# Two-layer sandwich transformer on 8 cores: bf16 copies of two weight matrices ahead of the kernel's work, and the last residual added on chip instead of by an accumulating store

### What is the reference?

```python
x = L0_attn_x                                     # (16, 2048, 1024) f32
x = x + _layernorm(_L0_attn_ref(_layernorm(x, axis=-1), ...), axis=-1)   # RWKV mixing
x = x + _layernorm(_L0_ffn_ref(_layernorm(x, axis=-1), ...), axis=-1)
x = x + _layernorm(_L1_attn_ref(_layernorm(x, axis=-1), ...), axis=-1)   # causal, 16 heads
x = x + _layernorm(_L1_ffn_ref(_layernorm(x, axis=-1), ...), axis=-1)    # mixture of LoRA
...
def _absmean_core(W):                             # _L0_ffn_ref quantizes W_fc and W_proj
    gamma = jnp.mean(jnp.abs(W)) + EPS
    Ws = W / gamma
    Wq = jnp.sign(Ws) * jnp.minimum(jnp.round(jnp.abs(Ws)), 1.0)
    return (Wq, gamma)
```

### What does the change do?

Two internal DRAM tensors, WfcB16 and WprB16, are filled with bf16 copies of the two weight matrices by two casting DMAs from DRAM to DRAM, issued on the GpSimd queue ahead of everything else in the program. The first pass of the quantization reads these copies, by DMAs of the SyncE queue, where it read the f32 matrices by casting DMAs of the GpSimd queue; the second pass is as before. In phase 4 the store of `x2t` in the middle of a block is removed, and the accumulating store of `fout` at its end is replaced by an addition on VectorE into `x2t` and a plain store of `x2t`.

```diff
--- before.py
+++ after.py
@@ -701,13 +701,13 @@
     P.dma("sync", lambda e: e.dma_start(out=lnb[:, :], in_=lnb_h.ap()),
           reads=[lnb_b], writes=[lnbB], tag="lnb_ld")
 
-    def quant(w_h, w_b, ntiles, cols, dest, destB, pfx):
+    def quant(w_h, w_b, w16_h, w16_b, ntiles, cols, dest, destB, pfx):
         for i in range(ntiles):
             bs, bsB = bstg[i % 2]
-            src = w_h.ap()[128 * i:128 * (i + 1), :]
-            P.dma("gpsimd", lambda e, bs=bs, src=src, cols=cols: e.dma_start(
+            src = w16_h.ap()[128 * i:128 * (i + 1), :]
+            P.dma("sync", lambda e, bs=bs, src=src, cols=cols: e.dma_start(
                     out=bs[:, 0:cols], in_=src),
-                  reads=[w_b], writes=[bsB], tag=f"{pfx}qld{i}")
+                  reads=[w16_b], writes=[bsB], tag=f"{pfx}qld{i}")
             P.op("scalar", lambda e, bs=bs, cols=cols: e.activation(
                     out=bs[:, 0:cols], in_=bs[:, 0:cols], func=AF.Abs),
                  reads=[bsB], writes=[bsB], tag=f"{pfx}qabs{i}")
@@ -752,8 +752,10 @@
                     out=dest[:, i * cols:(i + 1) * cols], in0=qs[:, 0:cols], in1=sgn[:, 0:cols]),
                  reads=[qsB, sgnB], writes=[destB], tag=f"{pfx}tmq{i}")
 
-    quant(wfc_h, wfc_b, EC, HFF, wfq, wfqB, "f")
-    quant(wpr_h, wpr_b, HC, D, wpq, wpqB, "p")
+    wfc16_h, wfc16_b = dram["WfcB16"]
+    wpr16_h, wpr16_b = dram["WprB16"]
+    quant(wfc_h, wfc_b, wfc16_h, wfc16_b, EC, HFF, wfq, wfqB, "f")
+    quant(wpr_h, wpr_b, wpr16_h, wpr16_b, HC, D, wpq, wpqB, "p")
 
     def emit_ln_stats(src_t, srcB, sq_t, sqB_, nchunks, tag):
         srcBl = srcB if isinstance(srcB, list) else [srcB]
@@ -1096,7 +1098,6 @@
     vh_h, vh_b = dram["vh"]
     vh_subs = dram["vh_subs"]
     out_h, out_b = dram["out"]
-    out_subs = dram["out_subs"]
     wo_h, wo_b = dram["woT"]
     bw_h, bw_b = dram["bwT"]
     bb_h, bb_b = dram["bb"]
@@ -1450,10 +1451,6 @@
             ln_apply(aout, aoutB, aout, aoutB, f"{blk}_l2a")
             P.op("vector", lambda e: e.tensor_add(out=x2t[:, :], in0=x2t[:, :], in1=aout[:, :]),
                  reads=[aoutB, x2tB], writes=[x2tB], tag=f"{blk}_rs1")
-            odst = out_h.ap()[s].rearrange("(c p) t -> p c t", p=128)[:, :, qb * QB:(qb + 1) * QB]
-            P.dma("gpsimd", lambda e, d=odst: e.dma_start(
-                    out=d, in_=ap3(x2t, 0, [[EC * QB, 128], [QB, EC], [1, QB]])),
-                  reads=[x2tB], writes=[out_subs[s * 4 + qb]], tag=f"{blk}_ocp")
             P.op("vector", lambda e: e.tensor_copy(out=xb[:, :], in_=x2t[:, :]),
                  reads=[x2tB], writes=[xbB], tag=f"{blk}_fb")
             P.op("scalar", lambda e: e.activation(out=sqx[:, :], in_=xb[:, :], func=AF.Square),
@@ -1543,11 +1540,12 @@
                  reads=[xbB], writes=[sqxB], tag=f"{blk}_osq")
             emit_ln_stats(xb, xbB, sqx, sqxB, f"{blk}_l4")
             ln_apply(fout, foutB, fout, foutB, f"{blk}_l4a")
+            P.op("vector", lambda e: e.tensor_add(out=x2t[:, :], in0=x2t[:, :], in1=fout[:, :]),
+                 reads=[foutB, x2tB], writes=[x2tB], tag=f"{blk}_rs2")
             dst = out_h.ap()[s].rearrange("(c p) t -> p c t", p=128)[:, :, qb * QB:(qb + 1) * QB]
             P.dma("gpsimd", lambda e, d=dst: e.dma_start(
-                    out=d, in_=ap3(fout, 0, [[EC * QB, 128], [QB, EC], [1, QB]]),
-                    accum_op=ALU.add),
-                  reads=[foutB], writes=[out_subs[s * 4 + qb]], tag=f"{blk}_st")
+                    out=d, in_=ap3(x2t, 0, [[EC * QB, 128], [QB, EC], [1, QB]])),
+                  reads=[x2tB], writes=[out_b], tag=f"{blk}_st")
     A.reset(base)
 
 
@@ -1597,7 +1595,7 @@
         else:
             kind = "ExternalInput"
         h = nc.dram_tensor(name, list(shape), dt, kind=kind)
-        if name in ("x1", "x2", "qh", "kh", "vh", "out"):
+        if name in ("x1", "x2", "qh", "kh", "vh"):
             n = 16 if name in ("x1", "x2") else 8
             b0 = nbuf[0]
             nbuf[0] += n
@@ -1611,6 +1609,16 @@
         for name, shape, dt in _PHASE_WEIGHTS[ph]:
             h = nc.dram_tensor(name, list(shape), dt, kind="ExternalInput")
             dram[name] = (h, _dbuf(name))
+    if 2 in pset:
+        for nm, srcn, shape in (("WfcB16", "WfcT", (D, HFF)),
+                                ("WprB16", "WprT", (HFF, D))):
+            h16 = nc.dram_tensor(nm, list(shape), BF16, kind="Internal")
+            b16 = _dbuf(nm)
+            dram[nm] = (h16, b16)
+            sh, sb = dram[srcn]
+            P.dma("gpsimd", lambda e, h16=h16, sh=sh: e.dma_start(
+                    out=h16.ap(), in_=sh.ap()),
+                  reads=[sb], writes=[b16], tag=f"cast_{nm}")
     pb = []
     for i in range(8):
         t = nc.alloc_psum_tensor(f"pb{i}", [128, 512], F32)
```

### Where does the old version spend its time?

One profiled execution on the slowest core, in us unless ns is written; L12 is line 12 of the kernel. 1 busy time (PEld: TensorE's weight loads), 2 busy tenths in 40 slices (PEclk: granted clock), 3 DMA queues, 4 the chain that ended last, 5 costly groups with the idle time before them and its releaser, 6 DMA issues.

```text
span 9253.7 us, 66965 instructions; the slowest of 8 cores (9232.6 to 9253.7 us)
## 1 busy us (share of the span) xinstructions
PE 4560.3 (49%) x21204; PEld 2287.2 (25%) x21204; DVE 3652.6 (39%) x3462; ACT 2494.4 (27%) x3966; POOL 1488.9 (16%) x868
## 2 busy tenths in 40 slices
PE   2323232324111564655556567455565755556575
PEld 1212121212100443444445423111111211111121
DVE  4545454545423445444453433324314032431403
ACT  2121222222143111111111111143353534335352
POOL 2323233232200111101111100010110101011010
PEclk8666666666555776777777778756666665665666
DMA  3101010101143000000000032311111021111100
GB/s 64 28 14 28 14 28 14 28 14 19 22 118 96 10 19 10 19 10 19 13 16 19 14 96 78 91 34 39 33 24 35 14 58 34 39 33 23 37 14 20
DMA packets 144132, 308.87 MB, mean 33 GB/s; under 512 B 9584, under 2 KB 66928, under 8 KB 141744
## 3 DMA queue, kind: packets, MB, share of 16 engines
q0 software_dynamic: 61696, 145.01, 7.2%
q1 hardware_dynamic: 82096, 159.59, 5.8%
HBM read 231.20 MB, written 109.18 MB: 37 GB/s over the span
## 4 chain that ended last, share of the span: by engine, by line
PE 40%; DVE 29%; ACT 14%; issue 7%; POOL 4%; DMA 2%; DVEq 2%; POOLq 1%; ACTq 1%; SPq 0%
PE pb L1376 5%; PE pb L452 5%; PE pb L836 5%; PE pb L875 5%; PE pb L1355 4%; ACT p_ptb L1362 3%; DVE p_hb L862 2%; DVE p_stat L780 2%; DVEq L178 2%; DVE p_s L852 2%; DVE p_s L857 2%; PE pb L1521 1%; PE pb L1436 1%; PE pb L1036 1%; DVE p_s L434 1%
## 5 line engine op out<-in xcount | busy, mean ns | idle before, releaser
L1355 PE MATMUL pb<-p_qa,p_khw 65*128 65x512 bf16 x1280 | 621.0, 540 | 389.1 <-ACT p_ptb L1362 379.1
L1362 ACT ACTIVATE p_ptb<-pb 128x512 bf16<-128x512 f32 x1280 | 696.9, 593 | 365.7 <-PE pb L1355 322.9
L875 PE MATMUL pb<-p_hb,p_wpq 128*128 128x256 bf16 x4096 | 526.0, 296 | 489.9 <-DVE p_hb L862 489.9
L1399 DVE TENSOR_SCALAR p_rbc<-p_rbc 64x512 f32<-64x512 f32 x128 | 53.6, 419 | 1373.8 <-ACT p_rbc L1395 1373.8
L1376 PE MATMUL pb<-p_ptb,p_vse 128*65 128x512 bf16 x1280 | 571.2, 596 | 25.9 <-POOL p_ptb L1366 25.8
L1366 POOL TENSOR_SCALAR_AFFINE_SELECT p_ptb<-p_ptb 128x512 bf16<-128x512 bf16 x512 | 301.7, 612 | 1728.4 <-ACT p_ptb L1362 1725.6
L875 PEld LDWEIGHTS pb<-p_hb,p_wpq 128*128 128x128 bf16 x4096 | 425.6, 105 | 597.4 <-issue 522.6
L836 PE MATMUL pb<-p_xln,p_wfq 128*128 128x256 bf16 x4096 | 483.0, 283 | 10.7 <-DVE p_xln L828 5.5
L836 PEld LDWEIGHTS pb<-p_xln,p_wfq 128*128 128x128 bf16 x4096 | 412.5, 101 | 87.2 <-issue 27.5
L349 PE MATMUL pb<-p_xb,p_onesc 128*1 128x256 bf16 x256 | 45.8, 339 | 735.8 <-ACT p_xb L403 726.1
L1355 PEld LDWEIGHTS pb<-p_qa,p_khw 65*128 65x128 bf16 x1280 | 125.1, 106 | 873.9 <-issue 869.0
(11 more groups left out here) (285 smaller groups left out, 8903.4 us busy)
## 6 DMA issues: line engine op xcount, KB each, us to landing
p_khw<-kh SPq DMA_DIRECT2D x160, 256.0 KB, 3.4
p_xin<-x SPq DMA_DIRECT2D x32, 1024.0 KB, 6.1
x<-p_xin POOLq DMA_DIRECT2D x32, 1024.0 KB, 5.1
x<-p_s POOLq DMA_DIRECT2D x16, 1024.0 KB, 10.0
p_qstg<-WfcT SPq DMA_DIRECT2D x8, 2048.0 KB, 8.0
p_qstg<-WprT SPq DMA_DIRECT2D x32, 512.0 KB, 3.9
p_xin<-x SPq DMA_DIRECT2D x8, 2048.0 KB, 7.7
p_x2t<-x SPq DMA_DIRECT2D x8, 2048.0 KB, 8.7
```

What stands on the lines that cost most here:

```text
L875: P.op("tensor", lambda e, dc=dc, hc=hc, bank=bank: e.matmul(pb[bank][0][:, 0:TT], wpq[:, hc * D + dc * 128: hc * D + dc * 128 + 128], hb[ ...
L1355: P.op("tensor", lambda e, h=h, km=km, kb=kb, bank=bank: e.matmul(pb[bank][0][:, 0:QB], kb[0:65, km * 128: km * 128 + 128], qa[0:65, h * Q ...
L1362: P.op("scalar", lambda e, pt=pt, bank=bank: e.activation(out=pt[:, :], in_=pb[bank][0][:, 0:QB], func=AF.Exp), reads=[pb[bank][1]], write ...
```

### How fast was the old version?

| what | before |
|---|---|
| time, median of 2 runs | 9341.1 us (9258.3 to 9423.9) |
| time of the profiled execution | 9255.25 us |
| its span on the slowest core | 9253.7 us |
| TensorE matmul busy | 4560.3 us (49%) |
| VectorE busy | 3652.6 us (39%) |
| ScalarE busy | 2494.4 us (27%) |
| GpSimd busy | 1488.9 us (16%) |
| software DMA queue (issued by GpSimd) | 145.01 MB, 7.2% of 16 engines |
| hardware DMA queue (issued by SyncE) | 159.59 MB, 5.8% of 16 engines |
| HBM read, written | 231.20 MB, 109.18 MB |

### Did it help?

Change in run time: +1.4%.

The changed kernel is slower: the ratio of its time to the time before is 1.0135, with a 95% interval from 1.0068 to 1.0202, or about 125 us (63 to 187) on 9255 us. The medians are 9456.72 us over 11 runs and 9419.36 us over 10 runs of before; they contain executions in which one die ran at a lower clock, which the ratio leaves out. The profiled executions took 9393.81 us and, before, 9255.25 us.

A forecast was written before the change was run, and what follows sets the result against it. The prediction took the kernel as a chain of short stages, TensorE busy for 49% of the span. Its terms, 100 - 40 + 31 + 15 = +106 us on 9255 us, gave 9360 us, range 9270 to 9470 us.

The forecast's parts named there:

- The slack is 40 us: Start of phase 1: Wk is there at 21.9 us, the first matmul on it stands at 62.52 us; slack 40 us.
- the 100 us for the start: Start: copies ahead of Wk on GpSimd's queue land it at about 162 us, adding 100 us to the first stage.
- The duration of the copies: Start: 16 MB of bf16 written, at 8.73 us per 1 MB cast load, estimated at 140 us.
- About 40 us saved: Quantization: plain bf16 loads shorten exposed loads of Wfc and Wproj, 5 x 4.4 + 16 x 1 = about 40 us saved.
- The last phase, 46 us: Phase 4: the addition ahead of the next block costs 7 x 4.43 = 31 us; the second sequence's start costs 15 us.

### Why the total was about right and two of its terms were not

The main cause of the slowdown: the two copies are GpSimd's own DMAs, and GpSimd's first drain in phase 1 returned only when everything on GpSimd's queue had landed. (A drain is the wait that the scheduler puts in front of an operation that depends on an earlier one of the same engine.) That held the first V projection, and with it all of phase 1, by 152 us: the addition on GpSimd that forms the projection's input (line 437) started at 220.63 us instead of 69.07 us. Three runs show it. With the copies issued behind the four weight loads, so that the first tile and its weights came as early as before, the same addition still waited until 221.36 us, and phase 1's last K projection came 145.6 us later than before. With the product in front of it moved to VectorE as well, so that no drain stood between, the addition ran at 61.02 us, some 150 us before the copies had landed; the wait moved to GpSimd's next drain, and of the 145.6 us only 28 were won. And with the two copies alone added to the kernel before, the loss was 149.6 us at the end of phase 1.

Point by point:

- The whole: I forecast 106 us on 9255 us, a ratio of 1.0115; measured was 1.0135 (1.0068 to 1.0202). The forecast time of 9360 us stood on the profiled execution of before; the median of 9456.72 us lies 97 us above it, and in those comparisons the median of before itself was 9419.36 us.
- "The slack is 40 us", and with it the 100 us for the start: this step failed. I took the wait for the weights Wk as the one that starts phase 1, and counted the time from their landing (21.9 us) to the first matmul on them (62.5 us) as room that would absorb part of the copies. The room was there, and it was worth nothing. The first tile needs GpSimd's addition at line 437 as well, and its drain waits for the queue's last DMA. Before, that was the store of x behind the weights Wo, and the addition stood idle for 8.84 us until 69.07 us, 0.23 us after the store's landing had released SyncE's load. With the copies, 155.4 us to the landing of the second, the addition came 151.6 us later: nearly their full duration. With the copies behind the weight loads the first matmul on Wk stood at 62.0 us and the kernel was as slow.
- The duration of the copies was estimated from one casting load of 1 MB at 8.73 us: 16 x 8.73 = 140 us against 155 us measured. That is the small part of the miss, 15 of 50 us.
- Not foreseen either: the first tile of x, on another queue, landed at 174 us instead of 30 us. It did not decide the time, because the drain ended later still, but it was a second wait of nearly the same length: the product in front of the addition was done at 204.65 us, 144 us later than before. I estimate from this that the changed kernel would have lost some 144 us at its start without the drain, too. The copies went in packets of 30 KB on average; with rows of 2 KB x landed at 39 us, and then the addition waited for the drain alone, until 235.41 us. The Trainium skill, DMA: Bandwidth & Descriptors, section "Queues, rings and completion order", says that each DMA engine takes turns between its queues packet by packet; the two landings go the way that this would have them, though no run here shows that the packets of the profile are those of the page.
- "About 40 us saved" in the quantization: exposed loads did get shorter, as forecast, but the size was too small; 73 us were won (from 150.0 us late in phase 1 to 76.5 us late at the end of the quantization). The sum itself counted 5 x 4.4 us for the loads of Wfc, where the chain has four, so its own rows give 34 us. The loads of Wproj took 2.6 us, not the 3.4 us of the load of keys that I had taken for them: that stage came 33 us closer (109.8 to 76.5 us), where I had 16. And the loads of Wfc gave 40 us where I had 22, because the first two, now on SyncE's queue, were issued at 2641.20 and 2675.66 us, ahead of phase 1's last store at 2678.62 us. Before, the first stood behind that store on GpSimd's queue and took 18.8 us to land, and GpSimd stood idle for 18.25 us between the two issues: a drain stood there too, which ended 0.12 us after the first load had landed. Moving the loads off GpSimd's queue took this wait away, and I had not seen it.
- The last phase, 46 us: about right. In the median of the eight cores phase 4 took 43 us more, and with the change of phase 4 alone 50 us more; the ratio of its times gives 31 us (7 to 56). The addition stood on the chain at each boundary, and where the second sequence begins the store and the load of keys stood on it as well, in that run for 7.57 and 10.24 us. At the other boundaries the store and the loads behind it did fit: in the changed kernel's first block the keys were requested at 6466.60 us and first used at 6484.59 us.

That the total came close was luck: the cost of the start was 50 us too low in the forecast and the gain of the quantization 33 us too low, and these go against each other.

What stays open: phase 4 of the changed kernel's profiled core took 63.5 us more than before (138.5 - 75.0), 20 us more than the median of the cores. It is the core with the lowest granted clock there (0.60 against 0.62 on six others); why its clock was lower isn't known. And no run has the same casting copies where no drain and no first load meets them: 16 MB copied on ScalarE's queue cost nothing that could be measured (a ratio of 1.0021, 0.9976 to 1.0066), but without a cast and from a later start.

### What carries over to other kernels?

Slack in front of the first use of a load says nothing of the other waits on the same queue: look for the last DMA of the queue that anything waits for, and for who waits. A long transfer can open several waits of about the same length at once, as the drain and the late first tile here, and then taking one away wins little. A DMA that GpSimd issues is also a debt of GpSimd's next drain, so a long transfer of its own is not in the background if GpSimd computes with dependent operations meanwhile; a line of idle time put down to "issue" behind a drain is the sign of it, and the kernel before had two, of 8.84 and 18.25 us. And when a load moves to another queue, look at what it no longer stands behind: for the loads of Wfc that gave more here than their shorter duration.

### What did the runs show of the hardware that I had not expected?

- GpSimd's drain is released by the landing of its own DMAs. In all eight traces, on every core, no drain of GpSimd that had DMAs of its own in flight ended before the last of them had landed; all ended 0.07 to 0.38 us after it, but for one on each core of the run with the product moved to VectorE, which ended 2.1 to 4.1 us after. In the kernel before, the changed one and the run with the copies alone, the addition behind the first drain started 0.23, 0.31 and 0.31 us after the load of SyncE that waits for the landing of GpSimd's last store (68.84 and 69.07, 220.32 and 220.63, 222.87 and 223.18 us). With the product in front of it moved to VectorE, and so without a drain, the addition ran at 61.02 us with the copies still on the way.
- Long rows shut other queues out. With the copies in packets of 30 KB on average the 4 KB load of the decay took 127.7 us, against 11.1 us before, and 3.0 us beside the same copies in rows of 2 KB.
- A copy between two places of HBM took 155.4 us for 16 MB of bf16 from f32 on GpSimd's queue, 177.6 us in rows of 2 KB, and 109.0 us as 16 MB of plain f32 in rows of 2 KB on a hardware queue, there beside the loads and stores of phase 1.
